# Last pass B reads q in place, and the scan's first tiles are loaded in another order

**Trace summary.** One profiled execution on the slowest core, in us unless ns is written; L12 is line 12 of the kernel. 1 busy time (PEld: TensorE's weight loads), 2 busy tenths in 40 slices (PEclk: granted clock), 3 DMA queues, 4 the chain that ended last, 5 costly groups with the idle time before them and its releaser, 6 DMA issues. The chain is left out here.

```text
span 4871.9 us, 147190 instructions
## 1 busy us (share of the span) xinstructions
PE 4689.2 (96%) x38254; PEld 4401.2 (90%) x38254; DVE 4238.5 (87%) x13980; ACT 3898.1 (80%) x10332; POOL 3782.9 (78%) x5129
## 2 busy tenths in 40 slices
PE   7899999999999999999999999999988899999996
PEld 6799999999999999999999999999977899999996
DVE  7899999999999999999999999999976788888884
ACT  5688888888888888888888888888867677777774
POOL 5688888888888888888888888888866377777775
PEclk9999999999999999999999999999999899999998
DMA  2255555555555555555555555555548499999999
GB/s 59 87 150 151 150 145 145 149 146 149 145 149 145 148 146 147 146 147 146 147 147 147 147 147 147 147 148 150 150 117 245 147 271 274 274 274 267 267 270 217
DMA packets 1849192, 822.43 MB, mean 169 GB/s; under 512 B 1251680, under 2 KB 1776864, under 8 KB 1844576
## 3 DMA queue, kind: packets, MB, share of 16 engines
q1 hardware_dynamic: 1844704, 818.82, 63.4%
q10 hardware_dynamic: 4224, 1.05, 0.1%
HBM read 415.96 MB, written 269.48 MB: 141 GB/s over the span
## 5 line engine op out<-in xcount | busy, mean ns | idle before, releaser
L531 POOL TENSOR_TENSOR x_t<-x_t,y 128x512 f32<-128x512 f32 x512 | 777.6, 1544 | 292.8 <-ACT y L447 292.8
L447 ACT ACTIVATE y<-bank,zbias 128x128 f32<-128x128 f32 x2112 | 775.5, 367 | 258.2 <-PE bank L424 75.6
L424 PE MATMUL bank<-y,VT 128*128 128x128 f32 x4216 | 878.4, 290 | 0.8 <-ACT y L447 0.7
L406 PE MATMUL bank<-th_t,WzT 128*128 128x128 f32 x4224 | 822.4, 277 | 41.5 <-DVE th_t L482 41.1
L701 PEld LDWEIGHTS bank<-WqT,xh 128*128 128x128 f32 x4096 | 538.4, 192 | 245.3 <-issue 245.3
L482 DVE TENSOR_TENSOR th_t<-x_t,bank 128x512 f32<-128x512 f32 x528 | 545.8, 1034 | 169.6 <-PE bank L406 119.1
L406 PEld LDWEIGHTS bank<-th_t,WzT 128*128 128x128 f32 x4224 | 645.4, 194 | 45.9 <-issue 26.7
L850 ACT ACTIVATE onT<-bank,orstd 128x128 f32<-128x128 f32 x1920 | 547.3, 368 | 137.9 <-POOL orstd L942 137.4
L424 PEld LDWEIGHTS bank<-y,VT 128*128 128x128 f32 x4216 | 629.5, 188 | 9.8 <-ACT y L447 2.2
L832 ACT ACTIVATE thT<-bank,srstd 128x128 f32<-128x128 f32 x1920 | 547.3, 368 | 81.0 <-POOL srstd L923 51.5
L964 POOL TENSOR_TENSOR rstd<-veps,minus_half 128x4 f32<-128x4 f32 x512 | 530.8, 1037 | 76.4 <-POOL veps L960 1.9
(11 more groups left out here) (147 smaller groups left out, 11446.5 us busy)
## 6 DMA issues: line engine op xcount, KB each, us to landing
x_t<-x_scratch SPq DMA_DIRECT2D x34, 4096.0 KB, 15.1
xin<-in_x SPq DMA_DIRECT2D x512, 256.0 KB, 2.9
qin<-q_image SPq DMA_DIRECT2D x512, 256.0 KB, 2.7
x2in<-in_x SPq DMA_DIRECT2D x512, 256.0 KB, 2.9
out<-x_t SPq DMA_DIRECT2D x248, 512.0 KB, 7.6
x_scratch<-x1o SPq DMA_DIRECT2D x768, 128.0 KB, 2.1
x_scratch<-x1o SPq DMA_DIRECT2D x512, 64.0 KB, 1.8
r_t<-r_scratch SPq DMA_DIRECT2D x68, 64.0 KB, 2.0
```

The source lines that it names most:

```text
L406: i = pe.matmul(z_b[c][g % 2][:, u * CC:(u + 1) * CC], WzT[:], th_t[c][:, g % 2, u, :], start=(u == 0), stop=False, skip_group_check=True)
L424: pe.matmul(z_b[c][g % 2][:, u * CC:(u + 1) * CC], VT[:], last, start=False, stop=(u == GS - 1), skip_group_check=True).then_inc(pre_ps[c], 1)
L447: act.activation(y[c][:, g % RING, u, :], z_b[c][g % 2][:, u * CC:(u + 1) * CC], ACT.Sigmoid, bias=zbias[:]).then_inc(y_sb[c], 1)
L531: pool.tensor_tensor(dst, dst, y[c][:, g % RING, :, :].rearrange("p u q -> p q u"), ALU.add).then_inc(slot_free[c], 1)
```

**Old kernel.**

- median of three runs: 4872.94 us (4872.52 to 4875.09)
- profiled execution, its own time: 4873.73 us
- profiled span: 4871.9 us
- TensorE busy: 4689.2 us, 96%
- VectorE, ScalarE, GpSimd busy: 4238.5, 3898.1, 3782.9 us
- granted TensorE clock: 0.99 of full

**Task.**

```python
def reference(x, w_qkv, w_out, b_out, g, W, V, gamma, beta):      # x: (16, 128, 128, 128) float32
    # attention over channels, per image, n = 128 * 128 tokens, 4 heads of 32
    h = (x - mean_c(x)) / sqrt(var_c(x) + 1e-6)
    q, k, v = split(w_qkv @ h)
    q = softmax(q, over the 32 of a head) * 32 ** -0.5
    k = softmax(k, over the n tokens)
    context = einsum('bhdn,bhen->bhde', k, v / n)
    o = w_out @ einsum('bhde,bhdn->bhen', context, q) + b_out
    x = x + (o - mean_c(o)) * rsqrt(var_c(o) + 1e-5) * g
    # recurrent layer over all tokens of an image
    t = tokens(x)
    u = (t - mean(t)) / sqrt(var(t) + 1e-5)                       # per token
    z = u @ W.T
    z = (z - mean(z, all tokens)) * rsqrt(var(z) + 1e-5) * gamma + beta
    y[t] = sigmoid(z[t] + y[t - 1] @ V.T)                         # y[-1] = 0, along the tokens of an image
    return from_tokens(t + y)
```

**Patch.** In the last pass B the projection reads q from `q_image`, without copies to `qin`, and its steps are written out instead of looped by four. While it runs, SyncE loads the warm-up's first tile in four pieces of 1 MB; for this the tiles of pass A are moved to the addresses that this tile covers, and the load waits until pass A has ended. Behind pass B, SyncE stores the second half of r before it loads the second tile, in two halves of 2 MB, with r's loads between them.

```diff
@@ images (all engines) @@
-            with eng.Fori(0, (NC - HEAD) // 4) as k:
-                for s in range(HEAD, HEAD + 4):
-                    tail(Tail(s, k))
-            for s in range(NC, NC + 6):
+            for s in range(HEAD, NC + 6):
                 tail(Tail(s))
@@ scan_dma @@
+        def first_x1(sp, i):
+            q = i * (CC // 2)
+            sp.dma_start(x1_t[1][0][:, q:q + CC // 2, :], x1_s[1][0, :, q:q + CC // 2, :]).then_inc(x1_first, 16)
...
+            load_r(NB - 1, 1)
+            first_x1(sp, 1)
+            sp.wait_ge(x1_first, 2 * 16)
+            sp.sem_inc(x1_in[1][0], 16)
             sp.wait_ge(bn_done, 1)
-            load_r(NB - 1, 1)
@@ sync @@
-                    if S.has(A2 - 4):
+                    if S.has(A2 - 4) and not (isinstance(b, int) and of(b, s - A2 + 4)[0] == B - 1):
                         sp.wait_ge(qh_sb, S.upto(A2 - 4))
...
                     if S.has(A2 - 3):
                         load_x2(*of(b, s - A2 + 3))
+                    if isinstance(b, int) and b == B and s in EARLY:
+                        sp.wait_ge(qh_sb, B * NC)
+                        sp.wait_ge(g_ps, B * NC)
+                        q = EARLY.index(s) * (CC // 4)
+                        sp.dma_start(x1_t[0][1][:, q:q + CC // 4, :], x1_s[0][NB - 1, :, q:q + CC // 4, :]).then_inc(x1_early, 16)
+            EARLY = (10, 15, 20, 25)
...
             sp.wait_ge(gram_ps, B * NC)
-            load_x1(sp, 0, NB - 1, 1)
-            load_x1(sp, 1, 0, 0)
+            sp.wait_ge(x1_early, 4 * 16)
+            sp.sem_inc(x1_in[0][1], 16)
+            sp.wait_ge(rT_sb, 4)
+            store_r(sp, 1)
+            first_x1(sp, 0)
             sp.wait_ge(r_st, COLS // Q * 16)
             scan_dma(sp)
@@ tensor, tail @@
-                    pe.wait_ge(q_in[S.slot(0, 4)], 16 * S.in_slot(0, 4))
                     if S.k is None and S.s < 2:
+                        pe.wait_ge(qh_sb, B * NC)
                         pe.wait_ge(m_sb, B)
...
-                        i = pe.matmul(o_t[S.slot(0, 2)][:, tile(t)], qin[:, S.slot(0, 4), tile(t)], MT[:], start=True, stop=True)
+                        i = pe.matmul(o_t[S.slot(0, 2)][:, tile(t)], q_image[:, S.s * CH + t * C:S.s * CH + (t + 1) * C], MT[:], start=True, stop=True)
@@ scalar, behind pass B @@
-                act.wait_ge(rT_sb, 2 * half + 2)
-                store_r(act, half)
+                if half == 0:
+                    act.wait_ge(rT_sb, 2)
+                    store_r(act, 0)
```

More of the change, by code:

```diff
@@ L132, in build @@
         r_in = [sem(f"r_in{p}") for p in range(2)]
+        x1_early, x1_first = sem("x1_early"), sem("x1_first")
         x1_in = [[sem(f"x1_in{c}{p}") for p in range(2)] for c in range(2)]
@@ L169, in build @@
         Wz = sa("Wz", [C, C])
-        xin = sa("xin", [C, 4, CH])
         bn6 = sa("bn6", [C, TL, 6])
@@ L177, in build @@
         w_mean = sa("w_mean", [C, 3])
-        xTs = sa("xTs", [C, 2, CH])
-        xhT = sa("xhT", [C, 4, TL, C + 1])
-        xh = sa("xh", [C, 2, CH])
         nmax = sa("nmax", [C, 2])
@@ L183, in build @@
         alpha = sa("alpha", [C, 4])
+        q_mx = sa("q_mx", [C, TL * HEADS])
+        q_sum = sa("q_sum", [C, TL * HEADS])
+        q_inv = sa("q_inv", [C, 2, TL * HEADS])
+        ssq = sa("ssq", [C, 2, TL])
+        orstd = sa("orstd", [C, 2, TL])
+        s6 = sa("s6", [C, TL, 6])
+        smv = sa("smv", [C, 2, TL, 2])
+        srstd = sa("srstd", [C, 2, TL])
+        x2in = sa("x2in", [C, 4, CH])
+        x1o = sa("x1o", [C, 4, CH])
+        sq = sa("sq", [C, 2, CH])
+        onT = sa("onT", [C, 2, CH])
+        thT = sa("thT", [C, 2, TL, C + 1])
         Gs = sa("Gs", [C, C])
@@ L187, in build @@
         MT = sa("MT", [C, C])
+        xin = sa("xin", [C, 4, CH])
+        xTs = sa("xTs", [C, 2, CH])
+        xhT = sa("xhT", [C, 4, TL, C + 1])
+        xh = sa("xh", [C, 2, CH])
         ek = sa("ek", [C, 2, CH])
         ekT = sa("ekT", [C, 2, CH])
-        q_mx = sa("q_mx", [C, TL * HEADS])
         qs = sa("qs", [C, 4, CH])
-        q_sum = sa("q_sum", [C, TL * HEADS])
-        q_inv = sa("q_inv", [C, 2, TL * HEADS])
         qhT = sa("qhT", [C, 2, CH])
         q_image = sa("q_image", [C, N])
-        x2in = sa("x2in", [C, 4, CH])
         qin = sa("qin", [C, 4, CH])
[L199 to L207, removed]
         gram, G = bank[0][:, 0:C + 1], bank[0][:, C + 1:2 * (C + 1)]
```

**Effect.** New time over old: 0.9985, so close to no change.

| | before | after |
|---|---|---|
| median | 4874.95 us (22 runs) | 4867.61 us (22 runs) |
| lowest and highest | 4871.92, 4877.03 | 4864.96, 4873.04 |
| profiled span | 4871.9 us | 4865.4 us |

The ratio is 0.9985 (95% interval 0.9979 to 0.9992): 7.3 us faster, at 0.15% within the 0.2% bound, and inside the range of 4859 to 4870.

A forecast was written before the change was run, and what follows sets the result against it. SyncE's five issues a step were taken to hold the last pass B, and blocked r stores and tile loads the seam; the scan was fixed, TensorE-bound. 7.2 + 2.3 = 9.5 us, less bursts: 9 us, 4864 us, 8 in 10 between 4859 and 4870.

The forecast's parts named there:

- the seam: From the last pass B's end to the scan's warm-up: second tile's first product 7 to 7.5 us earlier, summed as 7.2.
- the last pass: Last pass B, about 3637 to 3757 us: 2.3 us gained by reading q in place, less a little for 1 MB bursts.
- a story of order: After pass B: r stores go before the second tile, about 0.6 us each instead of 18.13 us for four.
- The price of the tile at the seam: Second tile's load after pass B: one 4 MB tile lands in 15.1 us, starting at about 3765.3.
- r's share of the seam: After pass B: r's loads and the handover between the second tile's halves add 1.5 us.
- q in place: Last pass B: one of SyncE's five issues a step goes, about 0.09 us each over 25 steps, 2.3 us.
- The bursts: Last pass B: four 1 MB pieces, each about 4 us, ahead of x loads, may lose some of the gain.
- The forecast's worst case: Last pass B: bursts delay x loads and stores over a step each; pass grows 10 us or more, about 4876 us.
- the scan only shift: Scan behind the seam: a fixed TensorE-bound stretch that only shifts, so all gains ahead of it count.

**Why the time came out as forecast, and two terms of the sum did not.**

The change made the kernel 7.3 us faster (4874.95 to 4867.61 us, ratio 0.9985, interval 0.9979 to 0.9992), where 9 us was forecast. The main cause is that the warm-up's first 4 MB tile no longer moves at the seam behind the last pass B: with and without that early load, the time from the first r store to the warm-up's second product was 20.97 and 30.39 us with r ahead of the tile, and 21.25 and 30.75 us with r behind it. The total is near because two misses cancel, which is luck: the seam gave 9.6 us and not 7.2, and the last pass lost 1.6 us where it was to gain about 1.8. Another 1.5 us were lost ahead of the pass and in the scan, where nothing was forecast.

The seam, here and below, runs from the last projection of the last pass to the warm-up's first product on its second tile, the "second product"; r are the per-token factors that the warm-up also waits for.

- **Where the seam's gain comes from.** The forecast told it mainly as a story of order: ScalarE's r stores took 18.13 us to issue behind 8 MB of loads, and were to be freed by going first. They were freed, to 2.27 us. Yet the order alone, with both tiles still at the seam, moved the second product by 0.1 us against the kernel before (30.39 against 30.47 us behind the first r store), and on top of the early load it added 0.3 us. Most of the 18 us of blocked issue were hidden behind the tiles' own transfer, for the DMA engines moved the tiles meanwhile (98% busy, at 404 GB/s, from the tiles' issue to the end of the block). Whichever of r and the tiles goes first, the other ends behind it.
- **A slip in the sum.** The forecast put the second product at about 3782 us, from 3789.68 before. That is 7.7 us earlier, and 7.8 by its own terms (the tile's start at 3765.3, and 15.1 and 1.5 us from there); it wrote 7 to 7.5 and added up 7.2. Half a microsecond of the seam's miss is this.
- **The price of the tile at the seam.** The forecast took 15.1 us, the profile's median from issue to landing of one 4 MB load. Nearly all those loads run in the scan, among output stores, with 268 GB/s moved in all. At the seam nothing else runs, and the kernel before moves its tiles at 423 GB/s with the DMA engines 98% busy (a row shows the stretch, the busy us and instructions of TensorE, its weight loads, VectorE, ScalarE and GpSimd, then the clock, the DMA share and GB/s):

```profile
3770.00:3775.00 5.00, 0.00 (x0) 0.00 (x0) 0.00 (x0) 0.00 (x0) 0.00 (x0) 0.50 0.98 423
```

4.19 MB at 423 GB/s are 9.9 us (an estimate), and the seam got 9.6 us shorter. The Trainium skill, page "DMA: Bandwidth & Descriptors", section Specifications, puts the fabric's ceiling at 435 GB/s; the trace's 423 comes near it and does not pass it. The same wrong price lay under an expectation of 52 to 55 us for the seam with both tiles and r first, which measured 49.3.
- **r's share of the seam.** The forecast gave r's loads and the handover between the two halves 1.5 us on top of the tile's 15.1. In the changed kernel the second product runs 15.3 us after the tile's first half is issued, all included, where 16.6 was forecast: the tile was priced about 5 us too high and the rest about 4 us too low. When the first half is issued, at 3767.24, the engines still have r's stores to do, and these pay poorly: between 3765 and 3768 us the engines are 88% busy and move 150 GB/s. The stores' pieces are 256 bytes long (64 floats). The Trainium skill, in the same page and section, gives 512 bytes as the least transfer for the full line rate; the trace agrees in direction, at 150 GB/s against 423. r's loads, 2.1 us from issue to landing by the profile's median, were awaited until 8.2 us after their issue, with 2 MB of the tile issued ahead of them, and until 17.8 us with 6 MB ahead.

```profile
3765.00:3768.00 3.00, 0.10 (x1) 0.00 (x0) 0.57 (x3) 0.00 (x0) 0.00 (x0) 0.73 0.88 150
```

- **q in place.** The forecast was 2.3 us, if SyncE's five issues a step held the pace at 3.03 us where TensorE could do 2.94. The size came out: without the 1 MB bursts the 25 steps took 73.7 us against 75.8 before, 2.1 less. The reason came out only in part, since the change also wrote the steps out. In the kernel before nothing waited for q or x in this stretch. With only its steps written out and q still copied, 11 steps from the eighth projection on took 32.6 us, against 33.5 before and 32.5 with q in place; only then did TensorE wait for q, and the 25 steps took 77.9 us in the one run made. So the loop held the pace at first, and the copies of q would have held it next; the 2.1 us need both changes. Busy DMA engines alone don't explain the pace: they were 97% busy before, and 98% with eight pieces of 512 KB, which took 73.8 us.
- **The bursts.** The four pieces of 1 MB were to take a little of that gain, 0.5 us by the forecast's sum. This term was far too small: the bursts cost 3.6 us, more than the whole gain of the pass without them (77.4 us with four pieces of 1 MB, 73.8 with eight of 512 KB). They don't cost their transfer time, which TensorE doesn't wait for. They block SyncE's queue: the next issue took up to 4.0 us, and the x load behind it came 1.6 and 2.7 us too late for VectorE. The forecast's worst case named this mechanism with a total of 4876 us; it came in part, at two of the four pieces. With pieces of half the size the kernel took 4862.8 us (ratio to before 0.9977, interval 0.9968 to 0.9986).
- **What the scan does with it.** The forecast had the scan only shift. From the second product to the end it took 1082.2 us before and 1082.8 after, so it did. The other variants lie between 1081.7 and 1085.0 us; that scatter is why stretches of the trace, and not the totals, carry the split above.

What stays open: the drain of the last pass, from its last projection to the first r store, took 17.4 us before and 17.3 after, but 18.3 to 18.9 in all five variants. From 15 to 18 us behind the last projection their granted clock was 0.50 to 0.64, near the lower level of 1.2 GHz, where the kernels before and after had 1.00, the full 2.4 GHz. In the kernel with q in place alone, a group of eight matmuls there took 2.09 us instead of 1.16. What TensorE did just before doesn't tell them apart: in the 5 us from 8.2 us behind the last projection it was busy 3.07 us in that kernel and 3.07 in the kernel before, both at full clock. Why the clock fell earlier was not settled. In the profile the drain took 1.4 us of the 2.1 that the pass of that kernel gave; its median, 4874.4 us, can't be told from before (ratio 1.0003, interval 0.9993 to 1.0012). The changed kernel also reached chunk 6 of the last pass 0.9 us later than before; no run was made for that, and over all seven traces this moment lies between 3664.2 and 3667.0 us.

**What to carry to other kernels.**

Between two stages, count the bytes that must move while the engines stand idle, and price them at the rate that the trace shows in that very stretch; here, moving 4 MB out of the gap saved 9.5 us, and sorting the transfers in it 0.3 to 0.4. A long blocked issue in the timeline is not time lost while the DMA engines are full behind it. When a load is moved into a busy stage, cut it to pieces that the issuing queue can swallow: 1 MB blocked the queue for up to 4 us and cost two stalls, 512 KB blocked it for at most 1.8 and cost none. When a change takes away a suspected limit and rewrites a loop at the same time, run each alone: here the loop was the first limit and the queue the second, and the forecast saw one of them.

**What the runs showed of the hardware.**

- A single issue can block for about the time of the load ahead of it. Of ScalarE's first four r stores, only the fourth did, 16.44 us with 8 MB of tile loads in the engines, and 6.60 us with 4 MB (the chain of waits of the kernel before, and of the one with the first tile early and the second issued ahead of r):

```profile
3759.21 0.40 ACTq L300
3759.65 0.64 ACTq L300
3760.32 0.55 ACTq L300
3760.90 16.44 ACTq L300
```

```profile
3764.22 0.58 ACTq L299
3764.83 6.60 ACTq L299
```

The loads were SyncE's and the store ScalarE's, so a second issuing engine did not get around it. In the last pass, 1 MB in one piece blocked one of SyncE's own x1 stores for 1.9 to 4.0 us. But r's four loads, issued behind 6 MB in the kernel with the new order alone, took 1.83 us together: the bytes ahead are not the whole condition, and what is was not tried.
- The same 4 MB transfer costs an estimated 9.9 us of DMA time in an empty stretch (at its 423 GB/s) and 15.1 us from issue to landing in the scan (268 GB/s in all).
- Two halves of 2 MB, interleaved with r's loads, landed within 15.3 us of the first issue; two tiles of 8 MB in all, in the same order, took 24.7 us. The second 4 MB thus cost 9.4 us, once more the rate of the empty stretch.
